# Transformer block on eight cores: the place of the filler matmuls inside an attention batch

### Which function is being tuned?

```python
h = layernorm(x)
q, k, v = (heads(h @ W.T + b) for W, b in ((Wq, bq), (Wk, bk), (Wv, bv)))
attn = softmax(causal(q @ k.T / 8))
x = x + layernorm(merge(attn @ v) @ Wo.T + bo)
quantize = lambda W: clip(round(W / (mean(abs(W)) + 1e-5)), -1, 1)
h = relu(layernorm(x) @ quantize(W1).T + b1)
x = x + layernorm(h @ quantize(W2).T + b2)
```

### What was edited?

In each batch the call of `fill` moves from ahead of the value matmuls to behind them and behind the copy of a finished pair's output (`ocopy`). The order on TensorE was scores, filler, values; it becomes scores, values, filler. On VectorE the masks still come first; the eviction of a filler job now comes behind `ocopy`. The same instructions are issued, the same number of times.

```diff
             rate = RATE_P if state["proj"] else RATE
             if g > 0:
                 rate += NORM_FILL if b == 2 else -NORM_FILL / (2 * g + 1)
-            done = fill(rate, g, pr)
             for m in (n - 2, n - 1):
                 if m >= 0:
                     steps.append(("pv", m))
                     if m % 4 == 3 and m // 4 + NB < len(chunks) // 4:
                         steps.append(("kvload", m // 4 + NB))
             if q > 0 and b == 0:
                 if g == 0 and q > 1:
                     steps.append(("nmul", q - 2))
                 steps.append(("ocopy", q - 1))
+            done = fill(rate, g, pr)
             if q > 0 and b == 1:
                 if pairs[q - 1][0] == 0 and g == 1:
                     steps.append(("nmul", q - 2))
                 steps.append(("norm", q - 1))
             if q > 0 and b == 2:
                 steps.append(("nmul", q - 1))
             at_end()
             behind(done)
```

### What did one profiled run look like?

How to read it: one execution, slowest core, us unless ns; L and a number is a source line. 1 busy time by engine, 2 the same in 40 slices (tenths; PEclk the granted TensorE clock), 3 DMA queues, 4 the chain that set the end, 5 groups by cost and what they waited for, 6 DMA issues and landing times.

```text
span 2496.9 us, 37130 instructions; the slowest of 8 cores (2483.5 to 2496.9 us)
## 1 busy us (share of the span) xinstructions
PE 2257.8 (90%) x11300; PEld 911.0 (36%) x11300; DVE 1086.1 (43%) x1799; ACT 1481.3 (59%) x1833; POOL 146.4 (6%) x270
## 2 busy tenths in 40 slices
PE   3897788899987999999999998999989999999898
PEld 1343333333332333333333333333333344444343
DVE  4266775676337754322342324232342243341503
ACT  0255877778865777777777777777767511213030
POOL 1001110111001100000000000000000000000000
PEclk8899998999998999999999999999999999999999
DMA  9568889667445643322333224322243022120201
GB/s 195 162 179 246 239 244 252 199 201 226 121 140 177 188 125 117 120 83 67 111 117 99 76 65 134 109 90 65 84 131 106 22 81 72 56 97 26 93 17 59
DMA packets 189387, 311.59 MB, mean 125 GB/s; under 512 B 81296, under 2 KB 107920, under 8 KB 189200
## 3 DMA queue, kind: packets, MB, share of 16 engines
q1 hardware_dynamic: 146640, 165.81, 23.2%
q0 software_dynamic: 42560, 143.42, 19.4%
HBM read 247.04 MB, written 71.30 MB: 127 GB/s over the span
## 4 chain that ended last, share of the span: by engine, by line
PE 69%; DVE 10%; issue 8%; ACT 7%; DMA 4%; SPq 1%; DVEq 0%; ACTq 0%; POOL 0%; POOLq 0%
PE pF L830 17%; PE pF L840 14%; PE pS L765 9%; PE pOA L783 7%; PE pOB L783 7%; ACT s_PT L1144 5%; PE pF L717 5%; PE pF L821 4%; PE pF L711 3%; DVE s_st L858 2%; DVE s_st L859 2%; PE pS L717 2%; DMA KV<-s_stV 1%; DVE s_z L1050 1%; DMA KV<-s_stK 1%
## 5 line engine op out<-in xcount | busy, mean ns | idle before, releaser
L1144 ACT ACTIVATE s_PT<-pS,s_cneg 128x1024 bf16<-128x1024 f32 (+3 forms) x1152 | 1132.4, 1038 | 313.8 <-PE pS L765 311.9
L840 PE MATMUL pF<-s_w2q,s_hT 128*128 128x512 fp8e4 x2048 | 488.3, 386 | 24.1 <-DVE s_z L1014 18.2
L830 PE MATMUL pF<-s_ln3T,s_w1q 128*128 128x512 bf16 x2048 | 479.6, 383 | 8.3 <-DVE s_hT L1027 4.4
L765 PE MATMUL pS<-s_q,s_kv 64*128 64x512 bf16 (+3 forms) x2304 | 355.3, 366 | 99.4 <-ACT s_PT L1144 89.1
L783 PE MATMUL pOA<-s_PT,s_kv 128*128 128x512 bf16 (+3 forms) x1152 | 416.6, 365 | 20.2 <-DVE s_PT L956 19.4
L783 PE MATMUL pOB<-s_PT,s_kv 128*128 128x512 bf16 (+3 forms) x1152 | 412.6, 364 | 0.0
L1090 ACT ACTIVATE s_rstd<-s_st,s_eps 128x1 f32<-128x1 f32 x128 | 37.6, 294 | 473.7 <-DVE s_st L861 473.4
L840 PEld LDWEIGHTS pF<-s_w2q,s_hT 128*128 128x128 bf16 x2048 | 187.4, 99 | 283.1 <-issue 91.8
L830 PEld LDWEIGHTS pF<-s_ln3T,s_w1q 128*128 128x128 fp8e4 x2048 | 186.3, 98 | 268.7 <-issue 71.8
L765 PEld LDWEIGHTS pS<-s_q,s_kv 64*128 64x128 bf16 x2304 | 95.8, 93 | 365.7 <-issue 350.5
L1027 DVE TENSOR_SCALAR s_hT<-pF,s_b1T 128x512 bf16<-128x512 f32 x134 | 100.5, 750 | 274.3 <-PE pF L830 274.0
(11 more groups left out here) (107 smaller groups left out, 1576.4 us busy)
## 6 DMA issues: line engine op xcount, KB each, us to landing
s_kv<-KV SPq DMA_DIRECT2D x288, 320.0 KB, 3.2
s_gbuf<-w POOLq DMA_DIRECT2D x128, 512.0 KB, 5.4
s_xb<-x SPq DMA_DIRECT2D x32, 512.0 KB, 7.2
s_xr<-x POOLq DMA_DIRECT2D x32, 512.0 KB, 5.7
X<-s_z POOLq DMA_DIRECT2D x32, 512.0 KB, 3.0
s_tb<-X POOLq DMA_DIRECT2D x32, 512.0 KB, 5.8
y<-s_y POOLq DMA_DIRECT2D x32, 512.0 KB, 2.9
KV<-s_stV SPq DMA_DIRECT2D x64, 192.0 KB, 4.4
```

Source lines behind the costliest of these rows:

```text
L765: m = e.matmul(pS[n % 2][:, par * 512 + lo:(par + 1) * 512], kv[ro, (c % 4) * 128:(c % 4 + 1) * 128], s_q[q % 3][ro, lo:512], start=True, ...
L830: m = e.matmul(bank[:], s_w1q[:, fc * 1024 + k * 128:fc * 1024 + (k + 1) * 128], s_ln3T[:, k * 512:(k + 1) * 512], start=(k == 0), stop=(k ...
L840: m = e.matmul(bank[:], s_hT[:, k * 512 + (t % 4) * 128:k * 512 + (t % 4 + 1) * 128], s_w2q[:, k * 1024 + half * 512:k * 1024 + (half + 1) ...
L1144: e.activation(hv(s_PT[n % 4][:])[:, :, lo:512], hv(pS[n % 2][:])[:, :, lo:512], AF.Exp, bias=s_cneg[:, 48 + pr:49 + pr], scale=0.125).the ...
```

### How long did it take before?

| | |
|---|---|
| time, median (lowest to highest) | 2498.88 us (2496.92 to 2807.06) |
| the profiled execution, its time and its span | 2498.46 us, 2496.9 us (cores 2483.5 to 2496.9) |
| TensorE busy; ScalarE; VectorE | 2257.8 us (90%); 1481.3 us (59%); 1086.1 us (43%) |
| the stretch 210 to 1970 us (attention) | TensorE busy 239.70 of its first 290 us, then 266.95, 283.85, 286.99, 284.93 of 300 us each, then 254.66 of 270 us |
| exponentials (L1144), ScalarE | 1152 instructions, 1038 ns mean |
| masks (L956), VectorE | 256 instructions, 286 ns mean |
| `gamma` reductions in the attention stretch (L880), VectorE | 49 instructions, 1211 ns mean |
| statistics for a layer norm (L858, L859, L861), VectorE | 0.69, 0.69 and 0.21 us |

### What did the forecast say?

The prediction took TensorE, busy some 95% of 800 to 1970 us, to bound the attention stretch. It summed 2499 + 65 (masks) + 25 (layer norm statistics) - 35 (given back) to about 2552 us, range 2488 to 2605.

### Did it help?

Run time went up by 4.6%.

The changed kernel takes 2609.85 us (median; 2608.67 to 2774.3), against 2497.9 us of the kernel before in the same comparison: a ratio of 1.0455, 95% interval 1.044 to 1.0471, some 112 us slower. The profiled core's span is 2608.7 us. The upper end, 2774.3 us, is an execution in which the cores of one die ran at a granted clock of 0.88 instead of 0.96; the ratio leaves such executions out.

A forecast was written before the change was run, and what follows sets the result against it.

The forecast's parts named there:

- Masks, forecast at 65 us: Attention's masked batches: values wait for VectorE's masks, 0.7 us in each of 64 early batches, 0.3 us in 64 later ones.
- Statistics held up by the later filler: Layer norms in attention: statistics hang on later evictions, ScalarE waits; some 45 cases, 0.6 us each reaching TensorE, about 25 us.
- 35 us given back: Attention stretch: gain set against the losses, from pair outputs copied during the filler and losses falling where TensorE waited anyway.
- 20 to 30 us for the copies: VectorE copies a pair's output during the filler, so layer norms queued behind start earlier: 20 to 30 us back.
- The other 10 us: Attention stretch: 10 us of the forecast losses falls where TensorE waited anyway.

### Why the direction was right and the size too small

The forecast was 2552 us, with 2605 us as its upper end; the kernel takes 2609.85 us instead of 2497.9. (The forecast's terms, 2499 + 65 + 25 - 35, add up to 2554.)

**The main cause is the wait of the value matmuls for masks.** TensorE computes the values of a batch from the exponentials of the batch before, and VectorE masks those that cross the diagonal. TensorE's wait for these masks grew from 19.4 to 103.6 us. With the masks left out of both kernels, the new order took 2511.93 us and the old one 2486.23: 25.7 us of the 112 remain, so masks account for some 86. With the masks kept but moved ahead of VectorE's other work, the new order took 2540.38 us and the wait fell to 22.7 us. The values used to stand behind about six filler matmuls; now they follow the scores at once, and the masks stand in VectorE's queue behind other work, much of it brought by the last filler job: its eviction (taking its result out of the accumulator), a weight reduction, a layer norm. In one batch the exponentials were done at 321.26 us and the masks began at 324.02, behind four other operations. That VectorE takes its queue strictly in order is also what the Trainium skill says (page "TensorE: Matmul & The Clock Gate", section "Architectural detail: the array is 16× 32×32, not 1× 128×128"); the trace agrees, in these 2.76 us.

**Masks, forecast at 65 us (0.7 us in each of 64 early masked batches, 0.3 us in 64 later ones): right mechanism, too small.** Measured growth of the wait: 51.1 us in the first four groups (45 forecast) and 33.1 us in the last four (19 forecast). The forecast named evictions and weight reductions as the work ahead of the masks and passed over the layer norms: in one late batch TensorE waited 3.17 us behind an eviction of 0.69 us and two operations of a layer norm of 1.28 and 0.75 us.

**Statistics held up by the later filler, forecast at 25 us: the total fits, in part by luck.** The step was that layer norm statistics come later, hold up ScalarE and through it the scores. What the order costs without masks is 25.7 us, but the wait for exponentials is only 11.9 us of it; 5.5 us are waits for copies, and TensorE's busy time is some 8 us longer. In the changed kernel ScalarE's wait for statistics grew in the last four groups, from 88.8 to 114.7 us, and with it the scores' wait for exponentials, from 61.1 to 80.1. Putting ScalarE's layer norm steps behind the exponentials took 66 us from the new order without masks, so such waits are there; how much of them the change added isn't shown, as the old order wasn't run that way.

**35 us given back, by copying a finished pair during the filler and by losses that fall where TensorE waited anyway: this step failed.** Nothing of the 20 to 30 us for the copies shows in the waits: VectorE's wait for the pair's last values rose from 58.4 to 82.3 us, and ScalarE's wait for statistics, which the earlier copies should have shortened, from 99.9 to 122.2. The other 10 us can be seen in the first four groups, where the scores' wait for exponentials fell from 28.0 to 17.3 us, but the last four groups took more than that back, and in all it rose from 89.1 to 97.4. Without the 35 us the forecast's own terms give 2499 + 65 + 25 = 2589 us. With 86 us for the masks they give 2610, but that is no test: 86 and 25.7 us are the two parts of the measured 112.

**A term that the forecast didn't have: the clock.** The same matmuls took TensorE 27 us longer (2250.5 and 2277.8 us, means of the six cores of each kernel whose records are complete), at a granted clock of 0.94 instead of 0.98 in the first four groups and 0.97 instead of 0.98 in the last four. With the masks moved ahead of VectorE's other work it was 2257.3 us, and between the two orders without masks it differs by only 7.6 us, so most of the 27 us comes with the waits for masks and is part of their 86. The length of these waits in sum doesn't set it: with the new order in masked batches only they came to 81 us on such cores, and TensorE was busy for 2257.2 us. What does stays open.

**Where the order was mixed, a third distance broke.** With the new order only in batches without masks the kernel took 2572.39 us, though its wait for masks was 27.9 us: in a pair's second batch the values came before the copy of the old pair was done, 39.5 us of waiting in 51 cases. Undoing part of a reordering makes seams of its own, so this run alone would have pointed at the wrong cause.

### What carries over to other kernels?

Filler work on the busiest engine also hides the latency of others: before it is moved, list which waits it covers, and look at what the engine that must answer still has in its queue, not at how busy it is on average (VectorE is 43% busy here, and late in half of the masked batches). A short operation that another engine waits for belongs ahead of longer ones that can wait, but not so early that its own engine stands for it: with the masks moved ahead, VectorE waited 228.8 us for exponentials, and 43 us of the loss stayed. An experiment that takes a suspected wait away in both orders says more than one that mixes the orders.

### What did the runs show of the hardware that was not expected?

A stall can cost more than its length. The stretch of a 2.81 us stall of TensorE in the changed kernel, windows of the trace, first before the stall, then in it, then behind it (length; busy us and instructions of TensorE's matmuls, its weight loads, VectorE, ScalarE and GpSimd; granted clock, DMA share, GB/s):

```profile
318.74:321.60 2.86, 2.86 (x16) 1.20 (x14) 1.91 (x3) 2.52 (x3) 0.53 (x1) 1.00 0.32 67
321.60:324.40 2.80, 0.03 (x2) 0.00 (x0) 2.76 (x5) 1.05 (x2) 0.00 (x0) 0.88 0.99 351
324.40:326.50 2.10, 2.05 (x6) 0.87 (x7) 1.63 (x4) 0.00 (x0) 0.84 (x2) 0.50 0.82 141
```

After 2.8 us with next to no matmul the granted clock is 0.50, the 1.2 GHz level, and a value matmul that otherwise takes 0.38 us takes 0.58 to 0.63. Over the second query group the mean granted clock was 0.90 after the change and 1.00 before it, and TensorE's busy time rose from 86.11 to 94.65 us, with ten records fewer.
